# Moving the first stage's self-weight copies from GpSimd to ScalarE in a graph network kernel

## The chip, the cores and the metric

The kernel runs on one core of one Trainium2 chip. The metric is device time in microseconds (us) of the whole program; a profiled execution also has a span, from its first to its last instruction. POOL is GpSimd, ACT is ScalarE, DVE is VectorE, PE is TensorE and SP is SyncE.

## The reference

The inputs are 12,500 nodes of 256 numbers (`x`) and 212,500 edges, sorted by target, 12,500 of them loops from a node to itself.

```python
agg = segment_sum(x[src], dst)                       # first stage
z   = (1 + eps_gin) * x + agg
z   = relu(z @ W1 + b1) @ W2 + b2
z   = (z - mean(z)) * rsqrt(var(z) + 1e-5) * gamma + beta + x
x1  = layernorm(x + z)
sup = segment_sum(edge_weight[:, None] * x1[src], dst)   # second stage
out = layernorm(x1 + relu(sup @ weight))
```

## The kernel before

**Edges and the ring.** The edges are cut into 831 pairs of 128-edge chunks and padded to 832. A ring in SBUF (`ring_rows`) has 32 slots, one for each pair; a slot holds two gathered rows of 256 numbers and, in a further column (`ring_self`), the weight of that edge if it is a loop, else 0. POOL fills it with one indirect transfer for each chunk (`gather`, L575), 1,664 in all. A round is 32 pairs, an eighth of work here is 8 pairs (`QUARTER`), 16 gathers; 26 rounds have 104 eighths. Round 0 is written out, the other 25 are a loop.

**Self weights.** DVE makes all of them once, in `selfT`. Behind the last gather of each eighth POOL copies 128x16 of them into the ring (`selves_of`, L581) and raises `s_selfed`. In round 0 the copies read `selfT`, and the first two stand together behind pair 15. In the loop they read `self_next`, a buffer of one round that SP loads by halves from `selfT` (L484), together with the next half of indices, `idx` (L482).

**Who follows.** SP's `follow` waits until an eighth's gathers have landed (L476), then for `s_selfed` (L478), and raises `s_landed` by 8 (L479). Where an eighth ends a half of the ring, SP starts the two loads above. POOL waits for `s_idx` at each half, and every four pairs for `s_entered` (L606), which PE raises when it has begun to read a pair: a slot is written again only behind that.

**Tiles.** PE sums by tiles of 128 nodes, 98 of them, some 8.5 pairs each (`sum_tile`, L1349): it reads the tile's row of `table` into registers, waits for one-hot matrices from DVE (`s_onehot`) and for `s_landed`, and multiplies them by the slots of 257 columns (L1363), the last column being the loops' weights. A pair that two tiles share is multiplied again at the start of the second (L1373). Four other small jobs stand between the groups of a tile: turning the sums, two layers of the network, and the sorting of the edges for the second stage (`pack`, L1446). PE, DVE and ACT go by `two_tiles(k)`: five written out, 42 in a loop, the rest written out. ACT's part is evictions and small transfers: `z_out`, `ranks_out`, `summed` of the first tile, `load_x`, `hidden_out`, `turned`, `summed` of the second tile, `keep_runs`, `stage`, `keep_z`.

**After it.** When the last tile is summed, the network's output is normalized by columns and rows; then the second stage gathers rows of `x1` through the same ring (L643) and has no self weights. At the start of the program SP also writes zeros over `x1_dram` (L464), ahead of `follow` in its queue.

Of the kernel before, what the change touches and what calls it, by code (L numbers as in the profile page):

```python
# [6 lines left out]
P = 128  # L7
# [4 lines left out]
RING = 32  # L12
HALF = RING // 2
AHEAD = HALF // 2
TWO = 2
QUARTER = RING // 4
FOUR = 4
# [40 lines left out]
def gnn(nc, x, src, dst, edge_weight, w1, b1, w2, b2, gamma, beta, eps_gin, w3, lists, stage_dram, z_dram, x1_dram, out):  # L58
# [30 lines left out]
    with ctx:  # L89
        def sb(name, shape, dt):  # L90
            return ctx.enter_context(nc.sbuf_tensor(name, shape, dt))
# [42 lines left out]
        parts_i = sb("parts_i", [P, 2, COLS], i32)  # L134
        current = sb("current", [P, 2, COLS], f32)
        tile_base = sb("tile_base", [P, NT], f32)
        self_next = sb("self_next", [P, RING, 2], f32)
        ranks_f = sb("ranks_f", [P, THIRDS + 1, NB1], f32)
        slot_is = sb("slot_is", [P, 2, WIDTH, SLOTS], f32)
        filled = sb("filled", [P, NB1], f32)  # L140
# [40 lines left out]
        ones = sb("ones", [P, 1], f32)  # L181
        zeros = sb("zeros", [1, 2 * D], bf16)
        unsorted_p = sb("unsorted_p", [P, 1], f32)
        row = work[0:1, 4000:4000 + 12 * (NT + 1)].rearrange("p (a t) -> p a t", a=12)
        row_i = work[0:1, 5200:5200 + 3 * NT].bitcast(i32).rearrange("p (a t) -> p a t", a=3)
        flag = sb("flag", [1, 3], f32)
        table = sb("table", [1, NT, 10], mybir.dt.uint16)
        sweeps = sb("sweeps", [1, 1], i32)
        w1s = sb("w1s", [P, KH, D], f32)
        w2s = sb("w2s", [P, KH, D], f32)  # L190
# [199 lines left out]
        def entry(eng, j, columns):  # L390

            _, values = nc.values_load_multi_w_load_instructions(
                table[0:1, ds(j, 1), columns].rearrange("a t f -> a (t f)"), engines=[eng.engine], min_val=0, max_val=MOST,
                skip_runtime_bounds_check_because=IN_RANGE)
            return values
# [18 lines left out]
        def stand(eng):  # L414


            eng.sem_inc(s_passed[eng.engine], 1)

        SHARED, NEW, HEAD, M4, M2, OFF, SWEEP, END, LOW, REP = range(10)
        NEW2, M42, HEAD2, M22, END2, PREV2 = range(6)
        MOST = max(ROUNDS * NT, PADP, TILE_ONES * NT)
        assert MOST < 1 << 16
# [3 lines left out]
        def _(sp):  # L428
# [41 lines left out]
            def follow(n_sweeps):  # L470

                with sp.Fori(0, n_sweeps) as sweep:
                    with sp.Fori(0, ROUNDS) as i:
                        r = sweep * ROUNDS + i
                        for g in range(4):
                            sp.wait_ge(s_gathered[g], r * (32 * QUARTER) + 32 * QUARTER)  # L476
                            stand(sp)
                            sp.wait_ge(s_selfed, r * 4 + g + 1)  # L478
                            sp.sem_inc(s_landed, QUARTER)  # L479
                            if g % 2 == 1:  # L480
                                h = g // 2
                                sp.dma_start(idx[:, h * HALF:(h + 1) * HALF, :],  # L482
                                             srcT[:, ds((i + 1) * RING + h * HALF, HALF), :]).then_inc(s_idx[h], 16)
                                sp.dma_start(self_next[:, h * HALF:(h + 1) * HALF, :],  # L484
                                             selfT[:, ds((i + 1) * RING + h * HALF, HALF), :]).then_inc(s_idx[h], 16)
                for h in range(2):
                    sp.wait_ge(s_idx[h], n_sweeps * (32 * ROUNDS) + 16)
                stand(sp)

            follow(n_sweeps)  # L490
# [70 lines left out]
        def _(pool):  # L561
# [15 lines left out]
                    in_offset=bass.IndirectOffsetOnAxis(ap=idx[:, q, c:c + 1], axis=0)).then_inc(s_gathered[q // QUARTER], 16)  # L577


            def selves_of(q, of):  # L580
                nc.gpsimd.tensor_copy(ring_self[:, q:q + QUARTER, :], of[:, q:q + QUARTER, :]).then_inc(s_selfed, 1)  # L581

            pool.wait_ge(s_first, 16)
            for h in range(2):
                for q in range(h * HALF, (h + 1) * HALF):
                    if q in (AHEAD, HALF):
                        pool.wait_ge(s_idx[h], 16)
                    for c in range(2):
                        gather(q, c)
                    if q == HALF - 1:  # L590
                        pool.wait_ge(s_selves, 1)
                        selves_of(0, selfT)
                        selves_of(QUARTER, selfT)
                    elif q > HALF and (q + 1) % QUARTER == 0:
                        selves_of(q + 1 - QUARTER, selfT)
            pool.wait_ge(s_table, 1)
            n_sweeps = pool.value_load(sweeps[0:1, 0:1], min_val=1, max_val=NT)

            with pool.Fori(1, n_sweeps * ROUNDS) as r:
                for h in range(2):  # L600
                    pool.wait_ge(s_idx[h], r * 32 + 16)
                    stand(pool)
                    for q in range(h * HALF, (h + 1) * HALF):
                        if q % FOUR == 0:

                            pool.wait_ge(s_entered, r * RING + (q - RING + FOUR + 1))  # L606
                            stand(pool)
                        for c in range(2):
                            gather(q, c)
                        if (q + 1) % QUARTER == 0:  # L610
                            selves_of(q + 1 - QUARTER, self_next)

            pool.wait_ge(s_targets, 1)
            pool.wait_ge(s_zero_rows, 16 * ZEROS)
# [69 lines left out]
        def _(dve):  # L684
            done = [0]

            def setup(ins):

                done[0] += 1
                ins.then_inc(s_setup, 1)  # L690

            def sync():
                dve.wait_ge(s_setup, done[0])
# [79 lines left out]
            setup(nc.vector.scalar_tensor_tensor(out=slo, in0=end, scalar=float(FOUR), in1=new, op0=ALU.add, op1=ALU.min))  # L773
            setup(nc.vector.scalar_tensor_tensor(out=shares, in0=newly, scalar=-1.0, in1=tmp, op0=ALU.add, op1=ALU.subtract))
            sync()
            for column, of in ((NEW, newly), (HEAD, end), (M4, send), (M2, begins), (END, new), (LOW, slo)):
                setup(nc.vector.tensor_tensor(table[0:1, :, column], of, tmp, ALU.subtract))
            setup(nc.vector.tensor_copy(table[0:1, :, REP], rep))
# [195 lines left out]
            def z_stats(m):  # L974
                dve.wait_ge(s_z, m + 1)
                stand(dve)
                for f in range(KH):
# [3 lines left out]
            dve.wait_ge(s_lists, TURNS)  # L981
            setup(nc.vector.tensor_tensor(selfT[:, :, :], srcT[:, 0:ROWS, :], dstT[:, :, :], ALU.subtract))
            sync()
            setup(nc.vector.scalar_tensor_tensor(out=selfT[:, :, :], in0=selfT[:, :, :], scalar=0.0, in1=wT[:, :, :],
                                                 op0=ALU.is_equal, op1=ALU.mult))
            sync()
            nc.vector.tensor_copy(selfT[:, PADP:PADP + RING, :], selfT[:, 0:RING, :]).then_inc(s_selves, 1)
            dve.wait_ge(s_selves, 1)
            setup(nc.vector.tensor_copy(p_iota, iota_f[:, 0:P]))
            sync()  # L990
# [320 lines left out]
        def _(pe):  # L1311
# [36 lines left out]

            def sum_tile(j, bank, others):  # L1349

                new, head, m4, m2, off, sweep, end, low, rep = entry(pe, j, slice(NEW, REP + 1))
                first = sweep * RING
                counted = first + off
                if not (isinstance(j, int) and j < 2):
# [5 lines left out]
                def add(p, ones_of, n):  # L1360
                    for b in range(n):
                        for c in range(2):
                            last = nc.tensor.matmul(wide, ones_of[:, b, c, :], summands[:, ds((p + b) & (RING - 1), 1), c, :].rearrange("p a d -> p (a d)"),  # L1363
                                                    start=False, stop=False)
                            if b == n - 1 and c == 0:

                                last.then_inc(s_entered, n)
                    return last
# [6 lines left out]
                with pe.If(new < m4):  # L1375
                    with pe.Fori(new, m4, 2 * TWO) as p:
                        for b in range(0, 2 * TWO, TWO):
                            pe.wait_ge(s_landed, p + first + (b + TWO))
                            pe.wait_ge(s_onehot, p + counted + (b + TWO + 1))
                            add(p + b, loop_of[:, b:b + TWO], TWO).then_inc(s_added, TWO)  # L1380
                with pe.If(m4 < head):
                    pe.wait_ge(s_landed, m4 + first + TWO)
                    pe.wait_ge(s_onehot, m4 + counted + (TWO + 1))
                    add(m4, loop_of[:, 0:TWO], TWO).then_inc(s_added, TWO)
                pe.wait_ge(s_onehot, head + counted + TILE_ONES)
                pe.wait_ge(s_landed, low + first)
                stand(pe)
                for g in range(HEADS):
# [115 lines left out]
                    stand(pe)  # L1504

            pe.sem_inc(s_quarter, PARTS)
            pe.sem_inc(s_added2, RING)
            for k in range(5):
                two_tiles(k, k)
# [146 lines left out]
        def _(act):  # L1656
# [97 lines left out]
            def ranks_out(k):  # L1754
# [3 lines left out]
                stand(act)  # L1758
                nc.scalar.activation(ranks_f[:, :, :], p_rank, ACT.Copy).then_inc(s_ranks_f, 1)  # L1759

            def two_tiles(k, old, sorts=True, loads=True):

                if old >= 3:
                    z_out(k - 3)
                if sorts:
                    ranks_out(k)
                summed(k, 0)
                if loads:
                    load_x(k + 1)
                if old >= 2:  # L1770
                    hidden_out(k - 2)
                if old >= 1:
                    turned(k - 1)
                summed(k, 1)
                if old >= 1 and (not isinstance(k, int) or k <= NS):
                    keep_runs(k - 1)
                    stage(k - 1)
                if old >= 3:
                    keep_z(k - 3)

            act.wait_ge(s_table, 1)
            act.wait_ge(s_selves, 1)
            for k in range(5):
                two_tiles(k, k)
            with act.Fori(5, NS) as k:
# [184 lines left out]
```

## Time and profile before

| | |
|---|---|
| median of 3 runs | 4302.68 us |
| the 3 runs | 4298.88, 4302.68, 4304.92 us |
| profiled execution: time / span | 4298.99 / 4297.1 us |
| busy in the span: PE, DVE, POOL, ACT | 3404.5, 2603.3, 3201.3, 414.1 us |
| mean granted TensorE clock | 0.919 of full speed |

Busy time leaves out waits, branches, register and semaphore instructions. The profiled execution lies near the fastest of the three runs. The first stage's gathers run from 7.16 to 2112.75 us.

### The profile page before, as it was taken

Reading aid. Unit: us, or ns where it says so; the run is one execution under the profiler, and the core shown is the slowest. Engines: PE = TensorE matmul, PEld = TensorE weight load, DVE = VectorE, ACT = ScalarE, POOL = GpSimd, SP = SyncE. Lnnn points to the kernel's source line nnn. Section 1 sums busy time; section 2 is a strip of 40 time slices with the busy share of each in tenths; the row PEclk is TensorE's granted clock in tenths of the full one; section 3 lists DMA queues with packets and bytes.
Section 4 is the critical chain, followed back from the end, with each engine's and each line's share of the span. In section 5 each row is a group of like instructions: output and inputs, shape, how many; then the busy total and the mean of one; then the engine's idle time right before and its main releaser. Section 6 shows DMA issues by size and latency. Waiting matters only on the chain.

```text
span 4297.1 us, 69357 instructions
## 1 busy us (share of the span) xinstructions
PE 3404.5 (79%) x16119; PEld 2813.5 (65%) x16120; DVE 2603.3 (61%) x5756; ACT 414.1 (10%) x1049; POOL 3201.3 (74%) x3456
## 2 busy tenths in 40 slices
PE   3877887877878788778737988888888888888887
PEld 3766666666766676667636766676666676666666
DVE  5887877877888788787475443443434434444343
ACT  0000000000000000000152000000000000000001
POOL 7777777777777777777647777777777777777775
PEclk7988988998989898898858999999999999999998
DMA  8444444444444444444594334344343443434433
GB/s 274 117 119 116 121 119 115 121 119 116 121 118 119 115 121 119 119 119 118 168 327 149 115 115 120 115 120 118 116 120 115 120 119 116 120 115 120 120 115 99
DMA packets 271185, 553.04 MB, mean 129 GB/s; under 512 B 85374, under 2 KB 147742, under 8 KB 271128
## 3 DMA queue, kind: packets, MB, share of 16 engines
q0 software_dynamic: 159424, 434.52, 35.1%
q10 hardware_dynamic: 62724, 70.85, 5.0%
q1 hardware_dynamic: 48980, 46.98, 3.4%
q8 instruction: 27, 0.44, 0.0%
q14 instruction: 30, 0.25, 0.0%
HBM read 489.80 MB, written 59.72 MB: 128 GB/s over the span
## 4 chain that ended last, share of the span: by engine, by line
POOL 64%; issue 22%; PE 6%; DMA 3%; SPq 2%; POOLq 1%; ACT 1%; DVE 1%; ACTq 0%; DVEq 0%
POOL ring L575 33%; POOL ring L643 31%; PE ps L1580 2%; PE ps L1363 2%; DMA x_dram<-ring 1%; SPq L464 1%; PE ps L1446 1%; POOLq L677 1%; ACT ring L1815 1%; POOL ring L581 0%; DMA ring<-in_x,idx 0%; DMA z_dram<-z_pair 0%; DMA ring<-x_dram,idx 0%; DMA ring<-in_x 0%; POOLq L678 0%
## 5 line engine op out<-in xcount | busy, mean ns | idle before, releaser
L575 POOL DMA_INDIRECT ring<-in_x,idx x1664 | 1591.5, 956 | 495.2 <-issue 473.1
L643 POOL DMA_INDIRECT ring<-x_dram,idx x1612 | 1525.9, 947 | 499.9 <-issue 495.4
L1580 PE MATMUL ps<-ring,work 128*128 x6448 | 1518.5, 391 | 304.7 <-SPq L542 300.1
L1580 PEld LDWEIGHTS ps<-ring,work 128*128 128x128 f32 x6448 | 1221.9, 194 | 585.7 <-issue 425.6
L1233 DVE TENSOR_SCALAR work<-ps,dstT,wT 128x256 f32<-128x256 f32 x1612 | 741.5, 533 | 1092.0 <-PE ps L1580 1029.2
L1363 PE MATMUL ps<-ring,ones_sb 128*128 x3324 | 915.2, 424 | 350.6 <-SPq L479 316.6
L1363 PEld LDWEIGHTS ps<-ring,ones_sb 128*128 128x128 f32 x3324 | 680.3, 212 | 502.3 <-issue 401.7
L1446 PEld LDWEIGHTS ps<-work 128*128 128x128 f32 x3384 | 430.9, 197 | 15.2 <-DVE work L936 0.3
L1446 PE MATMUL ps<-work 128*128 128x128 f32 x3384 | 429.3, 279 | 0.0
L951 DVE SCALAR_TENSOR_TENSOR ones_sb<-ps,tile_base,dstT 128x256 f32<-128x256 f32 (+1 forms) x294 | 311.6, 1099 | 67.1 <-PE ps L1346 30.5
L931 DVE TENSOR_TENSOR work<-ps,current 128x768 f32<-128x768 f32 x282 | 266.3, 944 | 16.5 <-PE ps L1446 16.5
L936 DVE TENSOR_TENSOR work<-slot_is,ps 128x768 f32<-128x768 f32 x282 | 265.1, 940 | 2.5 <-issue 2.5
L1875 ACT ACTIVATE work<-ps 128x512 f32<-128x512 f32 x49 | 29.3, 597 | 1423.2 <-PE ps L1610 1423.2
L928 DVE TENSOR_TENSOR slot_is<-ps,current 128x384 f32<-128x384 f32 x282 | 154.4, 548 | 6.7
L1373 PE MATMUL ps<-ring,ones_sb 128*128 x384 | 109.4, 408 | 41.5 <-issue 35.2
L864 DVE TENSOR_SCALAR runs_i<-ranks_f 128x50 int32<-128x50 f32 x47 | 9.7, 206 | 188.9 <-ACT ranks_f L1759 188.9
L855 DVE TENSOR_TENSOR ps<-ps,work 128x588 f32<-128x588 f32 x141 | 109.7, 778 | 20.7
L859 DVE TENSOR_REDUCE place_f<-ps 128x12 f32<-128x588 f32 x141 | 108.7, 771 | 20.6
L1620 PE MATMUL ps<-work 128*128 128x256 f32 x392 | 104.3, 391 | 8.0 <-DVE ones_sb L1264 7.9
L1413 PE MATMUL ps<-aggT,w1s 128*128 128x256 f32 x392 | 110.3, 408 | 0.0
L1373 PEld LDWEIGHTS ps<-ring,ones_sb 128*128 128x128 f32 x384 | 65.5, 190 | 65.4 <-issue 59.9
L1531 PE MATMUL ps<-ident,ones_sb 128*128 128x128 f32 x196 | 47.4, 420 | 75.5 <-DVE ones_sb L1134 49.5
(250 smaller groups left out, 2122.9 us busy)
## 6 DMA issues: line engine op xcount, KB each, us to landing
ring<-in_x,idx POOLq DMA_INDIRECT x1664
ring<-x_dram,idx POOLq DMA_INDIRECT x1612, 2.7
z_dram<-z_pair ACTq DMA_DIRECT2D x49, 256.0 KB, 2.7
ones_sb<-x_dram ACTq DMA_DIRECT2D x49, 256.0 KB, 3.7
x_dram<-zero_row SPq DMA_DIRECT2D x24, 512.0 KB, 8.9
ring<-z_dram SPq DMA_DIRECT2D x24, 512.0 KB, 6.2
ring<-in_x SPq DMA_DIRECT2D x24, 512.0 KB, 7.2
x_dram<-ring ACTq DMA_DIRECT2D x24, 512.0 KB, 5.0
```

Of the source, the lines that this page charges most:

```text
L575: nc.gpsimd.indirect_dma_start(out=ring[:, q, c, :], out_offset=None, in_=x, in_offset=bass.IndirectOffsetOnAxis(ap=idx[:, q, c:c + 1], ax ...
L643: nc.gpsimd.indirect_dma_start(out=ring[:, q, c, :], out_offset=None, in_=x1_dram, in_offset=bass.IndirectOffsetOnAxis(ap=idx[:, q, c:c + ...
L928: nc.vector.tensor_tensor(slot_is[:, q % 2, :, :], p_iota[:, 0:SLOTS].unsqueeze(1).to_broadcast([P, WIDTH, SLOTS]), current[:, 1, mine].un ...
L931: nc.vector.tensor_tensor(of_run[:, q, :, :], p_iota.unsqueeze(1).to_broadcast([P, WIDTH, P]), current[:, 0, mine].unsqueeze(2).to_broadca ...
L936: nc.vector.tensor_tensor(values[:, q, :, :, :], slot_is[:, q % 2, :, :].unsqueeze(3).to_broadcast([P, WIDTH, SLOTS, 2]), p_packed[:, :, m ...
L951: return nc.vector.scalar_tensor_tensor(out=to.rearrange("p b c n -> p (b c) n"), in0=p_iota.unsqueeze(1).to_broadcast([P, 2 * n, P]), sca ...
L1233: last = nc.vector.tensor_scalar(to[:, b, c, :], bucket_nodes, dstT[:, ds(at + b, 1), c], wT[:, ds(at + b, 1), c], ALU.is_equal, ALU.mult)
L1363: last = nc.tensor.matmul(wide, ones_of[:, b, c, :], summands[:, ds((p + b) & (RING - 1), 1), c, :].rearrange("p a d -> p (a d)"), start=F ...
L1373: nc.tensor.matmul(wide, shared_of[bank][:, 0, c, :], summands[:, ds((new + (RING - 1)) & (RING - 1), 1), c, :].rearrange("p a d -> p (a d)"),
L1413: last = nc.tensor.matmul(p_hid[:, f * 2 * P:(f + 1) * 2 * P], w1s[:, k, f * P:(f + 1) * P], aggT[:, k, :], start=(k == 0), stop=(k == KH ...
L1446: last = nc.tensor.matmul(p_pack, of_run[:, q, c, :], values[:, q, c, :, :].rearrange("p n f -> p (n f)"), start=(q == 0 and c == 0), stop ...
L1580: last = nc.tensor.matmul(to[:, t * D:(t + 1) * D], ones_of[:, b, c, t * P:(t + 1) * P], ring[:, ds((p + b) & (RING - 1), 1), c, :].rearra ...
```

## The change

ACT makes the copies into `ring_self`, straight from `selfT`. An eighth belongs to the tile in which it begins: two new columns of `table`, `FROM` and `UPTO`, hold for each tile the first such eighth and the one behind the last, and DVE works them out in the setup with six more small operations. `selves(j)` on ACT reads three entries of the table and loops over the tile's eighths; for each it waits for `s_entered` and copies 128x16. It stands behind `summed(k, 0)` for tile 2k+2 and at the end of `two_tiles` for tile 2k+3; tiles 0 and 1 come ahead of all. PE raises `s_entered` by 32 at the start, so that no wait's value is negative. SP no longer waits for `s_selfed`, PE does: once for each tile, against `UPTO`, and in the parts for tiles of more than 8 pairs as well. `self_next`, its 52 loads and the copy that continued `selfT` behind its end are gone.

```diff
@@ setup of row, row_i and table
-        row = work[0:1, 4000:4000 + 12 * (NT + 1)].rearrange("p (a t) -> p a t", a=12)
-        row_i = work[0:1, 5200:5200 + 3 * NT].bitcast(i32).rearrange("p (a t) -> p a t", a=3)
+        row = work[0:1, 4000:4000 + 14 * (NT + 1)].rearrange("p (a t) -> p a t", a=14)
+        row_i = work[0:1, 5400:5400 + 5 * NT].bitcast(i32).rearrange("p (a t) -> p a t", a=5)
-        table = sb("table", [1, NT, 10], mybir.dt.uint16)
+        table = sb("table", [1, NT, 12], mybir.dt.uint16)
-        SHARED, NEW, HEAD, M4, M2, OFF, SWEEP, END, LOW, REP = range(10)
+        SHARED, NEW, HEAD, M4, M2, OFF, SWEEP, UPTO, FROM, END, LOW, REP = range(12)
@@ SP, follow
                             stand(sp)
-                            sp.wait_ge(s_selfed, r * 4 + g + 1)
                             sp.sem_inc(s_landed, QUARTER)
...
-                                sp.dma_start(self_next[:, h * HALF:(h + 1) * HALF, :],
-                                             selfT[:, ds((i + 1) * RING + h * HALF, HALF), :]).then_inc(s_idx[h], 16)
                 for h in range(2):
-                    sp.wait_ge(s_idx[h], n_sweeps * (32 * ROUNDS) + 16)
+                    sp.wait_ge(s_idx[h], n_sweeps * (16 * ROUNDS) + 16)
@@ POOL
-            def selves_of(q, of):
-                nc.gpsimd.tensor_copy(ring_self[:, q:q + QUARTER, :], of[:, q:q + QUARTER, :]).then_inc(s_selfed, 1)
-
...
-                    if q == HALF - 1:
-                        pool.wait_ge(s_selves, 1)
-                        selves_of(0, selfT)
-                        selves_of(QUARTER, selfT)
-                    elif q > HALF and (q + 1) % QUARTER == 0:
-                        selves_of(q + 1 - QUARTER, selfT)
...
-                    pool.wait_ge(s_idx[h], r * 32 + 16)
+                    pool.wait_ge(s_idx[h], r * 16 + 16)
...
-                            pool.wait_ge(s_entered, r * RING + (q - RING + FOUR + 1))
+                            pool.wait_ge(s_entered, r * RING + (q + FOUR + 1))
...
-                        if (q + 1) % QUARTER == 0:
-                            selves_of(q + 1 - QUARTER, self_next)
@@ DVE, setup
+            from_i, upto_i = row_i[:, 3, :], row_i[:, 4, :]
+            setup(nc.vector.scalar_tensor_tensor(out=from_i, in0=newly, scalar=float(QUARTER - 1), in1=tmp, op0=ALU.add, op1=ALU.subtract))
+            setup(nc.vector.scalar_tensor_tensor(out=upto_i, in0=new, scalar=float(QUARTER - 1), in1=tmp, op0=ALU.add, op1=ALU.subtract))
+            sync()
+            setup(nc.vector.tensor_scalar(from_i, from_i, 3, None, ALU.arith_shift_right))
+            setup(nc.vector.tensor_scalar(upto_i, upto_i, 3, None, ALU.arith_shift_right))
+            sync()
+            setup(nc.vector.tensor_copy(table[0:1, :, FROM], from_i))
+            setup(nc.vector.tensor_copy(table[0:1, :, UPTO], upto_i))
...
-            nc.vector.tensor_copy(selfT[:, PADP:PADP + RING, :], selfT[:, 0:RING, :]).then_inc(s_selves, 1)
@@ PE, sum_tile
-                new, head, m4, m2, off, sweep, end, low, rep = entry(pe, j, slice(NEW, REP + 1))
+                new, head, m4, m2, off, sweep, upto, _, end, low, rep = entry(pe, j, slice(NEW, REP + 1))
...
                             pe.wait_ge(s_onehot, p + counted + (b + TWO + 1))
+                            stand(pe)
+                            pe.wait_ge(s_selfed, ((p + (b + TWO + QUARTER - 1)) >> 3) + sweep * 4)
...
                 pe.wait_ge(s_onehot, head + counted + TILE_ONES)
+                stand(pe)
+                pe.wait_ge(s_selfed, upto + sweep * 4)
+                stand(pe)
                 pe.wait_ge(s_landed, low + first)
@@ PE, before the first tile
+            pe.sem_inc(s_entered, RING)
@@ ACT
+            def selves(j):
+
+                sweep, upto, begin = entry(act, j, slice(SWEEP, FROM + 1))
+                with act.If(begin < upto):
+                    with act.Fori(begin, upto) as b:
+                        act.wait_ge(s_entered, b * QUARTER + sweep * RING + (QUARTER + 1))
+                        stand(act)
+                        nc.scalar.activation(ring_self[:, ds((b & 3) * QUARTER, QUARTER), :], selfT[:, ds(nc.s_assert_within(b, 0, ROWS // QUARTER - 1, skip_runtime_bounds_check_because=IN_RANGE) * QUARTER, QUARTER), :], ACT.Copy).then_inc(s_selfed, 1)
+
@@ ACT, two_tiles and ahead of it
                 summed(k, 0)
                 if loads:
+                    selves(2 * k + 2)
                     load_x(k + 1)
...
                 if old >= 3:
                     keep_z(k - 3)
+                if loads:
+                    selves(2 * k + 3)
 
             act.wait_ge(s_table, 1)
             act.wait_ge(s_selves, 1)
+            selves(0)
+            selves(1)
```

## Rows read from the trace of the kernel before

**Rows 1.** The page, part 4: the chain that ended last, by engine and line.

```profile
POOL 64%; issue 22%; PE 6%; DMA 3%; SPq 2%; POOLq 1%; ACT 1%; DVE 1%; ACTq 0%; DVEq 0%
POOL ring L575 33%; POOL ring L643 31%; PE ps L1580 2%; PE ps L1363 2%; DMA x_dram<-ring 1%; SPq L464 1%; PE ps L1446 1%; POOLq L677 1%; ACT ring L1815 1%; POOL ring L581 0%; DMA ring<-in_x,idx 0%; DMA z_dram<-z_pair 0%; DMA ring<-x_dram,idx 0%; DMA ring<-in_x 0%; POOLq L678 0%
```

**Rows 2.** Stretch table, first stage: start:end, length, busy us, clock, DMA share, GB/s.

```profile
7.16:2112.75 2105.59, 1637.67 (x8505) 1384.11 (x8505) 1654.65 (x3386) 175.80 (x535) 1614.06 (x1767) 0.89 0.44 128
```

**Rows 3.** Waits of POOL, 0 to 2280 us: total us, times, longest.

```profile
POOL ring L575 <- issue: 473.1, 1555, 0.3
...
POOL ring L575 <- DMA idx<-in_src: 4.1, 1, 4.1
POOL ring L575 <- PE ps L1363: 3.7, 12, 0.3
```

**Rows 4.** POOL's timeline, first stage: start us, length us, engine, line, operation.

```profile
93.68 0.98 POOL L575 DMA_INDIRECT ring<-in_x,idx  x1
...
1000.84 0.95 POOL L575 DMA_INDIRECT ring<-in_x,idx  x1 [0.30 <-issue]
1001.79 0.22 POOL L581 COPY ring<-self_next 128x16 f32<-128x16 f32 x1
1002.15 0.98 POOL L575 DMA_INDIRECT ring<-in_x,idx  x1
1003.44 0.94 POOL L575 DMA_INDIRECT ring<-in_x,idx  x1 [0.30 <-issue]
...
1022.42 0.98 POOL L575 DMA_INDIRECT ring<-in_x,idx  x1
...
1042.54 0.98 POOL L575 DMA_INDIRECT ring<-in_x,idx  x1
...
2092.99 0.97 POOL L575 DMA_INDIRECT ring<-in_x,idx  x1
```

**Rows 5.** POOL's timeline, second stage.

```profile
2294.00 0.95 POOL L643 DMA_INDIRECT ring<-x_dram,idx  x1 [0.30 <-issue]
...
2314.04 0.94 POOL L643 DMA_INDIRECT ring<-x_dram,idx  x1 [0.30 <-issue]
```

**Rows 6.** Copies of line L581 behind the first four: ns min/median/max.

```profile
L581 POOL COPY ring<-self_next x100: 214/219/271, 113.5 to 2112.8; 128x16 f32<-128x16 f32 x100
```

**Rows 7.** Two copies by ScalarE at L1684, the same columns.

```profile
L1684 ACT ACTIVATE srcT<-srcT x2: 217/224/232, 14.4 to 14.6; 128x32 int32<-128x32 int32 x2
```

**Rows 8.** ScalarE's timeline in one pair of tiles.

```profile
1062.25 0.84 ACT L1701 ACTIVATE hidT<-ps,cols 128x256 f32<-128x256 f32 x2 [7.00 <-PE ps L1413]
```

**Rows 9.** Groups of PE, 100 to 2112 us: busy us, mean ns, idle before.

```profile
L1363 PE MATMUL ps<-ring,ones_sb 128*128 x3206 | 882.3, 423 | 314.2 <-SPq L479 282.4 <-issue 26.2 <-DVE ones_sb L951 5.6
...
L1373 PE MATMUL ps<-ring,ones_sb 128*128 x372 | 106.0, 408 | 38.8 <-issue 35.2 <-DVE ones_sb L951 3.4
...
L1358 PE MATMUL ps<-zeros 1*128 1x257 bf16 x94 | 25.2, 268 | 47.1 <-issue 46.8
```

**Rows 10.** Waits of SP's queue, 100 to 2112 us.

```profile
SPq L417 <- DMA ring<-in_x,idx: 1901.8, 99, 20.7
```

**Rows 11.** The page, part 3: instruction queues, with packets and MB.

```profile
q8 instruction: 27, 0.44, 0.0%
q14 instruction: 30, 0.25, 0.0%
```

**Rows 12.** DVE's timeline at the start.

```profile
53.71 3.29 DVE L951 SCALAR_TENSOR_TENSOR ones_sb<-ps,tile_base,dstT 128x256 f32<-128x256 f32 x3 [7.34 <-issue]
```

**Rows 13.** PE's timeline at the start.

```profile
71.67 9.75 PE L1363 MATMUL ps<-ring,ones_sb 128*128 x36 [20.03 <-SPq L479]
```

**Rows 14.** The chain that ended last, end of the first stage.

```profile
2111.80 4.48 DMA ring<-in_x,idx
...
2116.36 0.03 SPq L478
...
2117.15 7.53 PE ps L1363 x20
```

More of the change, by code:

```diff
@@ L136, in gnn @@
         tile_base = sb("tile_base", [P, NT], f32)
-        self_next = sb("self_next", [P, RING, 2], f32)
         ranks_f = sb("ranks_f", [P, THIRDS + 1, NB1], f32)
@@ L476, in follow @@
                             sp.wait_ge(s_gathered[g], r * (32 * QUARTER) + 32 * QUARTER)
-                            stand(sp)
-                            sp.wait_ge(s_selfed, r * 4 + g + 1)
                             sp.sem_inc(s_landed, QUARTER)
@@ L983, in _ @@
             sync()
-            setup(nc.vector.scalar_tensor_tensor(out=selfT[:, :, :], in0=selfT[:, :, :], scalar=0.0, in1=wT[:, :, :],
-                                                 op0=ALU.is_equal, op1=ALU.mult))
-            sync()
-            nc.vector.tensor_copy(selfT[:, PADP:PADP + RING, :], selfT[:, 0:RING, :]).then_inc(s_selves, 1)
+            nc.vector.scalar_tensor_tensor(out=selfT[:, :, :], in0=selfT[:, :, :], scalar=0.0, in1=wT[:, :, :],
+                                           op0=ALU.is_equal, op1=ALU.mult).then_inc(s_selves, 1)
             dve.wait_ge(s_selves, 1)
@@ L1383, in sum_tile @@
                     pe.wait_ge(s_onehot, m4 + counted + (TWO + 1))
+                    stand(pe)
+                    pe.wait_ge(s_selfed, ((m4 + (TWO + QUARTER - 1)) >> 3) + sweep * 4)
                     add(m4, loop_of[:, 0:TWO], TWO).then_inc(s_added, TWO)
                 pe.wait_ge(s_onehot, head + counted + TILE_ONES)
+                stand(pe)
+                pe.wait_ge(s_selfed, upto + sweep * 4)
+                stand(pe)
                 pe.wait_ge(s_landed, low + first)
```

## The prediction

> **What bounds the kernel now.** I read the chain that ended last first. POOL holds 64% of it, and 22% is "issue", time that nothing in the profile ends; by line it is the gathers of the two stages, L575 with 33% and L643 with 31%, and L581, the copies that the change moves, with 0% [rows 1]. So the question is what sets POOL's pace in the first stage and whether a copy that is on no chain still costs it something.
>
> The stretch table comes next. In 2105.59 us of the first stage POOL is busy for 1614.06, PE for 1637.67, DVE for 1654.65 and ACT for 175.80 [rows 2]. No share of these is near full, so busy time names no bound; the waits do. POOL's waits in this stage are 1,555 gaps of at most 0.3 us that nothing ends, one wait of 4.1 us for the first indices, and 12 gaps put down to PE, again none above 0.3 us, the gap that every gather has anyway [rows 3]. POOL never stands still for the ring: it gathers without a break, and the others wait for it. SP's queue spends 1901.8 of 2012 us waiting for gathers to land [rows 10], and PE's largest idle time, 282.4 us, ends when SP reports a landing [rows 9]. The first stage lasts as long as POOL's row of instructions, and a saving there is worth its full size so long as nobody else becomes slower than POOL.
>
> **The change part by part.**
>
> *POOL loses 104 copies.* A copy lasts 0.219 us [rows 6], but that is not what it costs. The timeline shows one: a gather starts at 1000.84, the copy starts at 1001.79, the moment the gather ends, the next gather starts at 1002.15 and the one behind it at 1003.44 [rows 4]. Start to start that is 1.31 us across the copy, and 1.29 us for the gather after it, which also lasts 0.98 in place of 0.94. The plain step comes from the second stage, which has no copies: from 2294.00 to 2314.04 sixteen gathers take 20.04 us, 1.2525 each [rows 5]. Most of the copy lies in the gap of 0.30 us that a gather leaves before the next one anyway. So a copy costs (1.31 - 1.2525) + (1.29 - 1.2525) = 0.095 us.
>
> The sixteen gathers from 1022.42 to 1042.54 are a check: 20.12 us with one copy [rows 4], 0.08 above the second stage. Over 99 such periods, from 93.68 to 2092.99, the mean is 1999.31 / 99 = 20.195 us [rows 4], 0.155 above; that holds stray long gathers too, which I have no reason to put down to the copies. The bounds are wide: nothing, if the extra steps come from the loop and the waits at an eighth's edge, and 0.219 us, if all of a copy came back. I take 0.095, nearest to the single steps. One copy stands behind the last gather and delays none, so 103 x 0.095 = 9.8 us come off.
>
> *SP loses 52 loads and 104 waits.* SP was waiting for gathers nearly all the time [rows 10], so its queue gains nothing but the instructions between a landing and the report. At the stage's end the wait for `s_selfed` takes 0.03 us [rows 14]; with the gaps around it the report comes at most 0.1 us earlier, once, for the last eighth. The loads of indices stay; POOL has 32 gathers, 40 us, to issue between the landing that starts such a load and its wait for it, and only its first wait for indices shows in the trace, 4.1 us [rows 3]. A shorter wait on `s_idx` gives nothing.
>
> *ACT gains 104 copies and 98 reads of the table.* The nearest row is two ACT copies of 128x32, 0.224 us [rows 7]; half as many columns cost no more, so 104 x 0.224 = 23 us at most, with reads and branches perhaps 2 us for each tile. ACT is busy for 176 of 2106 us, and its gaps are like the 7.00 us before the first layer's eviction [rows 8]. The question is when. The copies for tile 2k+2 come right behind the eviction of tile 2k, while PE still has all of tile 2k+1 ahead, 2105.59 / 98 = 21.5 us; those for tile 2k+3 come when tile 2k+1 is done, with tile 2k+2 ahead. The ring wait in front of a copy asks that PE has begun the pair 23 before the eighth's first; tile 2k+2 ends 17 pairs behind tile 2k, so this is some six pairs back by then and doesn't hold ACT. Behind these copies on ACT stand `load_x`, `hidden_out` and `turned`, each late by the same 2 us, and PE asks for them a tile later. Cost: nothing, hidden by a tile of PE's work.
>
> The Trainium skill speaks against adding such branches: the page "Runtime: NRT & Kernel Launch", section "Instruction fetch mechanics", says that a taken branch to code outside the engine's small instruction window waits for a transfer to fetch it. The trace's nearest sight is the start, where DVE idles 7.34 us, ended by nothing, before its first one-hot [rows 12]. In the loops it shows none: the instruction queues moved 27 + 30 packets in the whole run [rows 11], hardly more than the 42 passes of one loop. By the row the sum stays; by the rule it would be the third rival's.
>
> *PE gains a wait, two markers and two table values for each tile.* The gaps that now hold a tile's table read and first waits are 47.1 / 94 = 0.50 us before L1358 and 38.8 / 93 = 0.42 before L1373 [rows 9]. Doubling both is the upper bound, 0.92 us; the lower is nothing. PE idles 282.4 / 94 = 3.0 us for each tile until rows land [rows 9], which covers either. With that cover gone it would be up to 0.92 x 98 = 90 us. The markers and waits inside the parts for larger tiles run seldom, since 8.5 pairs mostly take the batch of 8. Only the last tile has no cover; there PE's order is a chain, and I add 0.3 us. It is nearly given back by SP's 0.1 us; net 0.2.
>
> *The start.* DVE's six small operations put off `s_table` and the self weights by a us or two, and ACT's first reads may be slow. PE idles 20.03 us before its first sum at 71.67, waiting for SP [rows 13], and POOL asks for the ring first at 93.68 [rows 4], 22 us after PE's start. All of it is covered.
>
> The rest of the program hangs on the last tile and shifts as a whole. The sum for the profiled execution: 4298.99 - 9.8 + 0.2 = 4289.4 us, a span of 4287.5. This execution lies 3.7 us under the median of the runs, so against the median 4302.68 - 9.6 = 4293.1 us.
>
> **The rivals.** *The copies are free* (no change). They sit in POOL's idle gap, no chain names them, and what I see across them may belong to the edge of an eighth, where POOL also waits for the ring. Against it: the second stage waits for the ring every two pairs and still takes 20.04 us. Time: 4302.7 us.
>
> *Late self weights* (slower). PE now waits for ACT in person. If the copies come later than a tile ahead, PE's wait in `sum_tile` replaces POOL's pace. It decides from 3.0 us of added wait for each tile; at 4 us it gives 98 x 1.0 - 9.6 = +88, 4391 us. For it speaks that ACT's queue is in order and holds waits for PE, DVE and its own transfers ahead of the copies; against it, that a whole tile of 21.5 us lies between.
>
> *Code that is fetched again.* If PE's longer loop no longer stays loaded, and each pair of tiles pays one fetch like DVE's 7.34 us against the 2 x 3.0 us of idle time, 47 x 1.3 - 9.6 = +52, 4354 us. The same stall on ACT alone changes nothing, being shorter than a tile. The few packets [rows 11] speak against it.
>
> **How the numbers follow.** A measurement of this kernel can tell about 0.2%, 8.6 us, from no change. The forecast has 70%; with 0.08 to 0.13 us for each copy and runs that scatter by 3 us, its own range is 4288 to 4297 us, and I put 50 of its 70 beyond the 8.6 us and 20 within. Free copies have 17%, all within 0.2%. Late self weights have 8% and fetches 5%, both slower. That is 0.50 faster, 0.37 same, 0.13 slower. The range leaves out the two slower rivals and a tail of about 5% below, where the stray long gathers went with the copies (103 x 0.155 = 16 us): 4287 to 4304 us.
>
> **What would show it.** Right: POOL's steps at an eighth's edge all near 1.25 us, sixteen gathers in 20.03 us, the last gather some 10 us earlier, PE's idle time for landings lower by less than 90 us, and no PE wait ended by ACT. Wrong: periods still at 20.1 us (free copies), a PE wait for ACT's copy followed by gaps over 0.3 us in POOL's row (late), or PE idle time ended by nothing each pair of tiles and many more instruction packets (fetches).

## The result and the profile after

The changed kernel takes 4292.18 us (median of 11 runs, 4286.79 to 4296.44); the kernel before, run beside it, 4303.92 us (11 runs). The ratio is 0.9973, 95% interval [0.9965, 0.9981], so 0.27% or 11.7 us faster, between 8.2 and 15.1. The forecast was 4293.1 us and 9.6 us. The diff above shows the marker (`stand(sp)`) ahead of SP's wait as kept; in the kernel it went with the wait.

The profiled execution took 4294.53 us. Two lines of the page, part 4, answer to [rows 1], and two of part 3 to [rows 11]:

```profile
q8 instruction: 27, 0.44, 0.0%
q14 instruction: 31, 0.25, 0.0%
...
POOL 58%; issue 22%; PE 10%; DMA 3%; DVE 2%; SPq 2%; POOLq 1%; ACT 1%; ACTq 0%; DVEq 0%
POOL ring L627 32%; POOL ring L570 26%; PE ps L1354 5%; PE ps L1444 2%; PE ps L1579 1%; DMA x_dram<-ring 1%; SPq L463 1%; DMA ring<-in_x,idx 1%; DMA ring<-x_dram,idx 1%; DMA z_dram<-z_pair 1%; POOLq L661 1%; PE ps L1424 1%; ACT ring L1828 1%; POOLq L662 0%; PE ps L1411 0%
```

Line numbers moved: L570 is the first stage's gather, L627 the second's, L1354 PE's sums. The chain now passes through PE more often. Whether PE really held POOL is read from POOL's waits, 0 to 2280 us, as in [rows 3]:

```profile
POOL ring L570 <- issue: 502.4, 1648, 0.3
...
POOL ring L570 <- PE ps L1354: 4.6, 15, 0.3
POOL ring L570 <- DMA idx<-in_src: 3.8, 1, 3.8
```

It did not: the longest gap put down to PE is 0.3 us, what every gather has. POOL's timeline, beside [rows 4, 5], first stage and then second:

```profile
92.22 0.95 POOL L570 DMA_INDIRECT ring<-in_x,idx  x1 [0.30 <-issue]
...
1022.20 0.95 POOL L570 DMA_INDIRECT ring<-in_x,idx  x1 [0.30 <-issue]
1023.45 0.95 POOL L570 DMA_INDIRECT ring<-in_x,idx  x1 [0.30 <-issue]
...
1042.26 0.95 POOL L570 DMA_INDIRECT ring<-in_x,idx  x1 [0.30 <-issue]
...
2103.08 0.96 POOL L570 DMA_INDIRECT ring<-in_x,idx  x1 [0.30 <-issue]
...
2300.65 0.95 POOL L627 DMA_INDIRECT ring<-x_dram,idx  x1 [0.30 <-issue]
...
2320.70 0.94 POOL L627 DMA_INDIRECT ring<-x_dram,idx  x1 [0.30 <-issue]
```

Sixteen gathers take 20.06 us, like the second stage's 20.05, and no step stands out. This holds over the 100 eighths of the loop: the median step, from the start of a gather to the start of the next, is 1.254 us at each of the sixteen places. In the kernel before it was 1.250 to 1.252 us at fourteen places, 1.318 across the copy and 1.284 behind it, so a copy cost 0.066 + 0.032 = 0.098 us. The last gather starts at 2103.08, 8.7 us ahead of [rows 14]. The whole execution was only 4.5 us shorter than the profiled one of before: from the last gather of the first stage to the first of the second it took 2.3 us longer (139.65 in place of 137.36), and the gathers of the second stage took 2.8 us longer, by a longer plain step (the last section comes back to this); what follows the last gather took 0.8 us less.

PE's groups from 100 to 2112 us, beside [rows 9]:

```profile
L1354 PE MATMUL ps<-ring,ones_sb 128*128 x3221 | 908.9, 431 | 249.4 <-SPq L476 184.4 <-issue 39.7 <-ACT ring L1767 19.7
...
L1364 PE MATMUL ps<-ring,ones_sb 128*128 x372 | 110.7, 422 | 38.1 <-issue 35.1 <-DVE ones_sb L944 3.0
...
L1349 PE MATMUL ps<-zeros 1*128 1x257 bf16 x94 | 24.9, 265 | 88.1 <-issue 88.1
```

The idle time that ends with a landing fell from 282.4 to 184.4 us. The gap ahead of L1349, where the table is read, grew from 0.50 to 88.1 / 94 = 0.94 us for each tile. The new wait shows ahead of L1354. PE's waits there that no landing ended, first before and then after (total us, times, longest):

```profile
PE ps L1363 <- issue: 26.2, 57, 0.6
```

```profile
PE ps L1354 <- issue: 39.7, 44, 2.6
PE ps L1354 <- ACT ring L1767: 19.7, 21, 1.0
```

Such a gap was 26.2 / 57 = 0.46 us long and is 59.4 / 65 = 0.91 now. Where it shows, the additions thus cost PE 0.44 + 0.45 = 0.89 us, just under the bound of 0.92. In the other tiles a landing comes later and covers the wait, so that the mean over 94 tiles is 0.44 + 0.35 = 0.79 us, out of idle time.

The 19.7 us "ended by ACT" look like late self weights. ACT's timeline says otherwise:

```profile
996.32 0.38 ACT L1691 ACTIVATE agg<-ps 128x256 f32<-128x256 f32 x1
997.74 0.23 ACT L1767 ACTIVATE ring<-selfT  x1 [1.05 <-issue]
998.50 0.23 ACT L1767 ACTIVATE ring<-selfT  x1 [0.53 <-issue]
...
1020.49 0.23 ACT L1767 ACTIVATE ring<-selfT  x1 [2.91 <-issue]
```

and PE's timeline beside it:

```profile
1019.04 1.13 PE L1364 MATMUL ps<-ring,ones_sb 128*128 x4 [0.39 <-issue]
1021.09 3.35 PE L1354 MATMUL ps<-ring,ones_sb 128*128 x8 [0.91 <-ACT ring L1767]
...
1054.10 2.00 PE L1354 MATMUL ps<-ring,ones_sb 128*128 x8 [0.91 <-issue]
```

The tile that PE begins at 1021.09 got its copies at 997.74 and 998.50, right behind the eviction of the tile before last, 22 us early. The copy at 1020.49 is the next tile's. The gap is 0.91 us with it and 0.91 at 1054.10 without: PE's own commands. The other tiles are alike: told apart by the evictions ahead of them, the copies for tile 2 and all later ones end 13.5 to 40.3 us before PE's first new sum of their tile, 21.5 us by the median.

### The profile page after: what moved, and what is told of

Read it like the earlier page. It is cut to its first block, busy times and chain, and to the rows that moved or that the text cites. A ratio compares the mean times of both kernels' runs of the same rounds, so it can differ in the third digit from the quotient of the medians.

```text
span 4292.7 us, 70409 instructions
## 1 busy us (share of the span) xinstructions
PE 3430.7 (80%) x16119; PEld 2829.5 (66%) x16120; DVE 2603.4 (61%) x5761; ACT 435.3 (10%) x1154; POOL 3181.0 (74%) x3352
## 4 chain that ended last, share of the span: by engine, by line
POOL 58%; issue 22%; PE 10%; DMA 3%; DVE 2%; SPq 2%; POOLq 1%; ACT 1%; ACTq 0%; DVEq 0%
POOL ring L627 32%; POOL ring L570 26%; PE ps L1354 5%; PE ps L1444 2%; PE ps L1579 1%; DMA x_dram<-ring 1%; SPq L463 1%; DMA ring<-in_x,idx 1%; DMA ring<-x_dram,idx 1%; DMA z_dram<-z_pair 1%; POOLq L661 1%; PE ps L1424 1%; ACT ring L1828 1%; POOLq L662 0%; PE ps L1411 0%
## 5 line engine op out<-in xcount | busy, mean ns | idle before, releaser
L570 POOL DMA_INDIRECT ring<-in_x,idx x1664 | 1590.2, 956 | 510.8 <-issue 502.4
L627 POOL DMA_INDIRECT ring<-x_dram,idx x1612 | 1529.1, 949 | 497.7 <-issue 488.2
L1354 PE MATMUL ps<-ring,ones_sb 128*128 x3324 | 935.6, 431 | 267.5 <-SPq L476 201.9
L1354 PEld LDWEIGHTS ps<-ring,ones_sb 128*128 128x128 f32 x3324 | 696.5, 217 | 423.8 <-issue 316.4
L1364 PE MATMUL ps<-ring,ones_sb 128*128 x384 | 114.1, 422 | 40.2 <-issue 35.1
L1349 PE MATMUL ps<-zeros 1*128 1x257 bf16 x98 | 26.1, 267 | 112.9 <-issue 112.9
L1424 PE MATMUL ps<-hidT,w2s 128*128 128x256 f32 x392 | 114.7, 422 | 1.7 <-ACT hidT L1700 1.7
L1364 PEld LDWEIGHTS ps<-ring,ones_sb 128*128 128x128 f32 x384 | 67.1, 195 | 64.7 <-issue 58.9
```

Source lines behind the costliest of these rows:

```text
L570: nc.gpsimd.indirect_dma_start(out=ring[:, q, c, :], out_offset=None, in_=x, in_offset=bass.IndirectOffsetOnAxis(ap=idx[:, q, c:c + 1], ax ...
L627: nc.gpsimd.indirect_dma_start(out=ring[:, q, c, :], out_offset=None, in_=x1_dram, in_offset=bass.IndirectOffsetOnAxis(ap=idx[:, q, c:c + ...
L1364: nc.tensor.matmul(wide, shared_of[bank][:, 0, c, :], summands[:, ds((new + (RING - 1)) & (RING - 1), 1), c, :].rearrange("p a d -> p (a d)"),
L1424: last = nc.tensor.matmul(p_out[:, f * 2 * P:(f + 1) * 2 * P], w2s[:, k, f * P:(f + 1) * P], hidT[:, k, :], start=(k == 0), stop=(k == KH ...
```

## The experiments

Each version ran beside the kernel before on the same chip. For POOL's copies put back, the copies left out, the first run of SP's wait and the five copies the kernel before took 4292.91 us; for the others, on another chip, 4291.81. Between the two chips, and with the result above, only ratios are compared.

**POOL's copies back, for nobody.**

```diff
+            def selves_of(q):
+                nc.gpsimd.tensor_copy(scratch[:, q:q + QUARTER, :], selfT[:, q:q + QUARTER, :]).then_inc(s_scratch, 1)
...
+                            stand(sp)
+                            sp.wait_ge(s_scratch, r * 4 + g + 1)
                             sp.sem_inc(s_landed, QUARTER)
...
+                        if (q + 1) % QUARTER == 0:
+                            selves_of(q + 1 - QUARTER)
```

> The changed kernel, with POOL's 104 copies put back at their old places, into a scratch buffer that nobody reads; SP waits for them as before. ACT still makes the real copies, and the 52 loads stay away. Mine (a copy costs POOL 0.095 us between two gathers): the 9.8 us come back, 4302 us, ratio 1.000 to before; sixteen gathers take 20.1 us. Rival (the copies are free, the gain came from the loads or from SP's queue): no loss, 4292 us, ratio 0.9973.

Measured: 4292.44 us, ratio 0.9999 [0.9990, 1.0008]. The gain is gone, and with it the rival that the loads made it, since they stayed away. POOL's timeline in this kernel:

```profile
1000.96 0.95 POOL L574 DMA_INDIRECT ring<-in_x,idx  x1 [0.30 <-issue]
1001.91 0.20 POOL L580 COPY scratch<-selfT 128x16 f32<-128x16 f32 x1
1002.27 0.97 POOL L574 DMA_INDIRECT ring<-in_x,idx  x1 [0.16 <-issue]
1003.55 0.94 POOL L574 DMA_INDIRECT ring<-in_x,idx  x1 [0.31 <-issue]
...
1022.40 0.98 POOL L574 DMA_INDIRECT ring<-in_x,idx  x1 [0.16 <-issue]
```

The steps are back at 1.31 and 1.28 us, sixteen gathers at 20.13.

**The copies left out, and nothing else.**

```diff
-                            sp.wait_ge(s_selfed, r * 4 + g + 1)
+                            sp.wait_ge(s_selfed, g + 1)
...
-                        if (q + 1) % QUARTER == 0:
-                            selves_of(q + 1 - QUARTER, self_next)
```

> The kernel before, with the 100 copies of the loop left out on POOL and nothing in their place: the ring keeps the self weights of its first round, so the kernel leaves out the later rounds' self weights. The 52 loads, SP's marker and a constant wait stay. Mine: 100 x 0.095 = 9.5 us less than before, 4294.4 us, ratio 0.9978, the same as the whole change. Rival (the loads or the waits were the gain): 4303.9 us, ratio 1.000.

Measured: 4284.54 us, ratio 0.9981 [0.9972, 0.9990], 8.4 us less. That is 0.084 us for each of 100 copies (0.043 to 0.12 by the interval). The loads were all there, ACT and PE did nothing more, and the gain is that of the whole change within the intervals.

**SP waits for ACT, PE does not.**

```diff
+                            stand(sp)
+                            sp.wait_ge(s_selfed, r * 4 + g + 1)
                             sp.sem_inc(s_landed, QUARTER)
...
                 pe.wait_ge(s_onehot, head + counted + TILE_ONES)
-                stand(pe)
-                pe.wait_ge(s_selfed, upto + sweep * 4)
-                stand(pe)
                 pe.wait_ge(s_landed, low + first)
```

(and the same for the two waits inside the parts for larger tiles)

> The changed kernel, in which SP waits for ACT's copies before it reports a landing, as it did for POOL's, and PE does not wait for them. Mine (POOL sets the pace, PE's added commands are hidden): 4292 us, ratio 0.9973, with PE's idle time for landings higher than in the changed kernel by the some 70 us that its added commands took. Rival (PE's own wait is part of the gain, or a cost): a ratio that differs from 0.9973 by over 0.001.

Measured: 4278.91 us, ratio 0.9967 [0.9955, 0.9979], 0.0006 under the changed kernel's 0.9973. So it ran again beside the changed kernel:

> The changed kernel again, beside the others on one chip. Mine: ratio 0.997 to 0.998, as without the copies. Sixteen gathers take 16 plain steps; where the plain step itself differs between two executions by some thousandths of a us, in both stages, the total differs by a few us with no change of the code.

> The version in which SP and not PE waits for ACT's copies, again, since its first measurement lay 3 us under the changed kernel's ratio. Mine: POOL sets the pace in both, so the ratio is that of the changed kernel run beside it, within 0.001; the lower time came with a lower plain step (1.251 in place of 1.255 us) in both stages. Rival (PE's own wait costs the changed kernel 3 us or more): again lower by 0.0007 or more, with the same plain step as the changed kernel.

Measured together: the changed kernel 4281.71 us, ratio 0.9975 [0.9964, 0.9985]; this one 4279.97 us, 0.9972 [0.9961, 0.9983]. They can't be told apart: no difference shows by who waits for the copies. My figure for PE was a miss. Its idle time for landings rose by only 20 us over the changed kernel run beside it (188.1 in place of 168.0), not by some 70; it would be 47 if the gaps put down to DVE, 33.5 us in place of 6.6, waited for landings too, which the trace leaves open. The gap ahead of L1351, which reads the table, stayed at 88.1 us, because the longer row is still read. PE's groups in the repeated run, 100 to 2100 us, and one line of its waits:

```profile
L1356 PE MATMUL ps<-ring,ones_sb 128*128 x3212 | 887.8, 424 | 244.7 <-SPq L478 188.1 <-DVE ones_sb L946 33.5 <-issue 22.6
...
L1351 PE MATMUL ps<-zeros 1*128 1x257 bf16 x94 | 24.9, 265 | 88.1 <-issue 88.1
...
PE ps L1356 <- issue: 22.6, 53, 0.6
```

Only the wait's share went: the gaps ahead of the sums that nothing ends are back at 22.6 / 53 = 0.43 us.

**Five copies for one, in the kernel before.**

```diff
-                            sp.wait_ge(s_selfed, r * 4 + g + 1)
+                            sp.wait_ge(s_selfed, r * 20 + (5 * g + 5))
...
+                for again in range(4):
+                    nc.gpsimd.tensor_copy(scratch[:, again, q:q + QUARTER, :], of[:, q:q + QUARTER, :]).then_inc(s_selfed, 1)
                 nc.gpsimd.tensor_copy(ring_self[:, q:q + QUARTER, :], of[:, q:q + QUARTER, :]).then_inc(s_selfed, 1)
```

> The kernel before, with five POOL copies in place of one behind each eighth, four of them into a scratch buffer. Mine: the first copy lies mostly in the gap of 0.30 us and costs 0.095; each further one costs its step, 0.14 us by the two copies that stood together at the start, so 4 x 0.14 x 103 = 58 us more, 4362 us; at most the whole duration, 4 x 0.219 x 103 = 90 us. Rival (copies are free): under 10 us more, 4304 to 4314 us.

Measured: 4345.83 us, ratio 1.0126 [1.0110, 1.0141], 52.9 us more. POOL's timeline:

```profile
1002.38 0.95 POOL L576 DMA_INDIRECT ring<-in_x,idx  x1 [0.30 <-issue]
1003.33 0.60 POOL L583 COPY scratch<-self_next 128x16 f32<-128x16 f32 x4
1003.88 0.20 POOL L584 COPY ring<-self_next 128x16 f32<-128x16 f32 x1
1004.22 0.98 POOL L576 DMA_INDIRECT ring<-in_x,idx  x1
```

From 1002.38 to 1004.22 are 1.84 us, 0.53 above the step with one copy: 0.13 us for each further copy, against 0.095 for the first. 103 such places make 55 us (58 were expected, at 0.14), and 52.9 arrived: time on POOL's row passes to the end nearly one for one.

**Copies that come late.** The first version moves the copies for tile 2k+2 to the end of `two_tiles(k)`; the second puts twelve chained copies of 128x512 ahead of them.

```diff
-                    selves(2 * k + 2)
                     load_x(k + 1)
...
                 if loads:
+                    idle_for(k, 12)        # second version only
+                    selves(2 * k + 2)
                     selves(2 * k + 3)
```

> The changed kernel with ACT's copies for tile 2k+2 put off by a tile, to the end of two_tiles(k), just ahead of those for tile 2k+3. They now come when PE is about to start that tile. By the trace of the changed kernel the copies stand ready some 2.3 us after PE begins the tile and PE asks for them after some 2 us, so PE waits up to a us for each pair of tiles; its idle time for landings is 184.4 us, 3.9 us for each of 47 pairs. Mine (hidden by that idle time): ratio 0.9973. Rival (each wait of PE for ACT passes on to POOL): 47 x 0.5 to 1 us, 0.003 to 0.008 more, no gain left.

Measured: 4283.46 us, ratio 0.9980 [0.9971, 0.9989], against 0.9975 for the changed kernel beside it; no loss that can be told. PE's waits, 100 to 2100 us, show that it did wait for ACT, and where the time came from:

```profile
PE ps L1354 <- SPq L476: 111.9, 25, 14.6
...
PE ps L1354 <- issue: 60.6, 50, 2.9
PE ps L1354 <- ACT ring L1767: 48.6, 26, 3.1
```

In the changed kernel beside it these were 168.0, 44.9 and 16.6: the gaps put down to nothing or to ACT grew by 48 us, which are the waits for ACT, and 56 us of waiting for landings went. POOL's longest gap for PE stayed at 0.3 us.

> As e4_late_0, with twelve copies of 128x512 on ACT ahead of the late copies, each behind the one before: some 0.6 us and a wait each, 9 us in all for each pair of tiles. PE's wait is then some 9.5 us in each pair against 3.9 us of idle time to lose. Mine: PE becomes the bound, 47 x 5.6 = 260 us more, 4550 us, and POOL shows gaps that PE ends. If a whole tile of slack (21 us) stands behind PE instead, the time stays at 4292 us.

Measured: 4537.30 us, ratio 1.0571 [1.0555, 1.0587], 245.5 us more than the kernel before and 255.6 more than the changed kernel, where 260 were expected. POOL's waits, 0 to 2300 us:

```profile
POOL ring L572 <- issue: 483.5, 1574, 1.5
POOL ring L572 <- PE ps L1356: 228.4, 85, 8.7
```

and PE's and POOL's timelines about one such wait, PE first:

```profile
1038.96 1.13 PE L1366 MATMUL ps<-ring,ones_sb 128*128 x4 [0.39 <-issue]
1049.91 3.79 PE L1356 MATMUL ps<-ring,ones_sb 128*128 x8 [9.82 <-DVE ones_sb L946]
```

```profile
1049.47 0.95 POOL L572 DMA_INDIRECT ring<-in_x,idx  x1 [0.30 <-issue]
1057.87 0.95 POOL L572 DMA_INDIRECT ring<-in_x,idx  x1 [7.46 <-PE ps L1356]
```

PE stands 9.82 us ahead of its sums (the row names DVE; ACT's first late copy ran from 1048.80 to 1049.03, just before PE went on). A few us later POOL stands 7.46 us for a free slot, and 228.4 us of such gaps make up most of the loss. This is the rival of late self weights, brought about on purpose.

## Why the prediction was right

**POOL's row of instructions is the first stage's length.** Shown from both sides: copies taken out, 8.4 us less; put back, the gain gone; four more each, 52.9 us more.

**A copy costs 0.095 us and not 0.219.** The prediction read this from one place; the medians of all places give 0.098. Leaving 100 out gave 0.084 [0.043, 0.12]; the whole change 11.7 us, or 10.1 us beside the others, against 9.6 forecast. Most of the first copy lies in a gather's gap of 0.30 us, and a further one, which finds that gap taken, costs 0.13. The rival of free copies is out, and so is the doubt that the long steps belong to the edge of an eighth: with the copies gone they are gone. The stray long gathers that the prediction set aside stayed: 15 steps of the loop were over 1.4 us before and 14 after.

**SP's loads and wait give nothing.** The loads stayed in the version without copies and were gone in the one with copies for nobody; time followed the copies both times. The version in which SP waits again showed no loss.

**ACT hides its copies.** They took 0.23 us each against 0.224 in [rows 7] and came 22 us early. No PE wait ended by ACT was to appear; the trace names 21, and they are a releaser wrongly inferred from an event nearby, as the equal gaps of 0.91 us and the copies' lead of at least 13.5 us show. The version with SP's wait gave a time that can't be told apart.

**PE's additions are hidden.** Their 0.79 us for each tile came out of 3.0 us of idle time. The bound held, but one of its two rows was the wrong one: the gap ahead of L1373 [rows 9], now L1364, kept its size (38.8 and 38.1 us), and the wait fell ahead of the sums. One sign of being right failed: PE's idle time for landings was to fall by less than 90 us and fell by 98.0. The additions are 0.79 x 94 = 74 us of that. PE's sums also took longer, 431 ns in place of 423 for one matmul, and landings came sooner; these shares were not taken apart.

**Code that is fetched again did not happen.** The instruction queues moved 58 packets after 57, and the longest gap ahead of L1349, where a tile begins, is 1.5 us. The Trainium skill's page "Runtime: NRT & Kernel Launch", section "Instruction fetch mechanics", says that a taken branch out of the engine's current instruction window waits for a fetch. No run here shows such a wait in the loops, nor that a branch there leaves the window, so the rule is not tested.

**Where it would have failed.** Lateness of PE is free up to its idle time for landings, 184.4 / 47 = 3.9 us for each pair of tiles after the change (from 6.0 before), and beyond that it costs, by the two versions with late copies: some 48 / 47 = 1.0 us for each pair vanished, and 9.82 - 0.91 = 8.9 us, by the gap shown, cost 255.6 / 47 = 5.4 against the changed kernel, near 8.9 - 3.9 = 5.0.

## What to carry to other kernels

Where one engine issues without a break, price an instruction on it by the steps from start to start around it, not by its duration: here 0.095 us for a copy of 0.219. Moving even such crumbs to an engine with idle time paid their sum here, as long as the work that others wait for was done well ahead. Read the slack that remains as well: this change gave PE's idle time for landings away by a third, and the next addition there finds 3.9 us for each pair of tiles in place of 6.0.

## What the runs showed of the hardware that was not expected

The plain step of the same gathers differs between these kernels, and it repeats for the same kernel. From its first gather to its last, the second stage has 1,611 steps of the same instructions. They took 2016.66 us in the kernel before, 2019.44 and 2019.37 us in the two traces of the changed kernel, and 2014.00 and 2013.91 us in the two traces of the version in which SP waits, which are of two chips. The first stage shows it too. In the changed kernel 1,599 steps took 2103.08 - 92.22 = 2010.86 us, 1.2576 each. In the repeated run of the version in which SP waits the same steps took 2003.49 us, 1.2530 each:

```profile
92.26 0.95 POOL L572 DMA_INDIRECT ring<-in_x,idx  x1 [0.30 <-issue]
...
2095.75 0.95 POOL L572 DMA_INDIRECT ring<-in_x,idx  x1 [0.30 <-issue]
```

That is 7.4 us in one stage with no change of POOL's work, nearly the size of the effect studied; about 2 us of it are stray gathers of over 1.4 us (14 and 7 of them), the rest is the step. Since it repeats, it is no scatter from execution to execution. The medians don't show it in full, though: these two kernels, run beside each other, are 8.5 us apart in their profiled executions (4291.58 and 4283.05 us) and 1.7 us in their medians. Its cause was not looked into and stays open, and so does whether the other executions have it. It is part of why two profiled executions differed by 4.5 us where eleven runs each differed by 11.7.
